# Second attention: K and Q from one 64-row matmul per image, K made channel by channel and turned

## The edit

The function for both attentions is split in two. The first attention stays as it was. In the second, one matrix WKQ1 replaces WQ1, WK1 and BK1: its upper 64 rows hold (Wk, Wq) for the first image, its lower 64 rows (Wq, Wk) for the second. One matmul per image, 64 rows in and 128 out, gives K of the first image and Q of the first in bank aP, and Q of the second and K of the second in bank bP. VectorE makes K in two halves, with bias and relu in one instruction each; TensorE turns K (four transposes), and ScalarE copies it out of PSUM. ScalarE makes Q in two halves, which end up with the two images swapped; `linear_context` places its blocks accordingly. The first attention's function loses only branches that it did not take.

```diff
+    "WKQ1": np.block([[Wk.T, Wq.T], [Wq.T, Wk.T]])
-    "WQ1": twice(Wq.T), "WK1": twice(Wk.T), "BK1": np.broadcast_to(np.tile(bk, 2), (P, P))
...
+    xsP, aP, bP, ktP = m.PS[2], m.PS[3], m.PS[4], m.PS[7]
+    up, low = slice(0, C), slice(C, P)
...
 # TensorE
                 i, two, _, _ = chunk(k, u, 1)
-                if live(i) and layer == 0:
-                    pe.wait_ge(s.ek, i + 1)
+                if live(i):
+                    pe.wait_ge(s.k0, i + 1)
+                    pe.wait_ge(s.k1, i + 1)
                     if after(i, 1):
                         pe.wait_ge(s.ekt, i)
                     for t in range(T):
                         mm = nc.tensor.transpose(ktP[:, t * P:(t + 1) * P], ek[two][:, t * P:(t + 1) * P], m.w("I"))
                     mm.then_inc(s.ktp, 1)
                 i, two, _, _ = chunk(k, u, 2)
                 if live(i):
                     pe.wait_ge(s.xs, i + 1)
-                        if after(i, 1):
-                            pe.wait_ge(s.kb, i)
-                        for t in range(T):
-                            mm = nc.tensor.matmul(kP[:, t * P:(t + 1) * P], xs_side[two][:, t * P:(t + 1) * P], wk,
-                                                  start=True, stop=True)
-                    mm.then_inc(s.k, 1)
                     if after(i, 1):
-                        pe.wait_ge(s.eq, i)
-                    nc.tensor.matmul(qP[:, :], wq, xs_at(i, two), start=True, stop=True).then_inc(s.q, 1)
+                        pe.wait_ge(s.q0, i)
+                        pe.wait_ge(s.k1, i)
+                    nc.tensor.matmul(aP[:, :], m.w("WKQ1")[up, :], xs[two][up, :], start=True, stop=True)
+                    nc.tensor.matmul(bP[:, :], m.w("WKQ1")[low, :], xs[two][low, :], start=True, stop=True).then_inc(s.kq, 1)
...
 # ScalarE: rstd of i + 4, then
-                    act.wait_ge(s.kb, i + 1)
-                    nc.scalar.activation(ekT[two], ek[two], ACT.Relu).then_inc(s.ekt, 1)
                     act.wait_ge(s.xsp, i + 1)
                     nc.scalar.activation(xs[two], xsP[:, :], ACT.Copy).then_inc(s.xs, 1)
+                    act.wait_ge(s.ktp, i + 1)
+                    nc.scalar.copy(ekT[two], ktP[:, :]).then_inc(s.ekt, 1)
-                    act.wait_ge(s.q, i + 1)
-                    nc.scalar.activation(eq[:, cols(i)], qP[:, :], ACT.Relu, bias=m.w("bq1")).then_inc(s.eq, 1)
+                    act.wait_ge(s.kq, i + 1)
+                    nc.scalar.activation(m.A[up, cols(i)], bP[up, :], ACT.Relu, bias=m.w("bq1")[up, :]).then_inc(s.q1, 1)
+                    act.wait_ge(s.k0, i + 1)
+                    nc.scalar.activation(m.A[low, cols(i)], aP[low, :], ACT.Relu, bias=m.w("bq1")[low, :]).then_inc(s.q0, 1)
...
 # VectorE: stats of i + 5, center of i + 4, copy of kx of i, then
-                        nc.vector.tensor_tensor(tiles(ek[two]), tiles(kP[:, :]),
-                                                m.w("BK1").unsqueeze(1).to_broadcast([P, T, P]), ALU.add).then_inc(s.kb, 1)
+                    dve.wait_ge(s.kq, i + 1)
+                    if after(i, 2):
+                        dve.wait_ge(s.ktp, i - 1)
+                    nc.vector.tensor_scalar(ek[two][up, :], aP[up, :], m.w("bk1")[up, :], 0.0, ALU.add,
+                                            ALU.max).then_inc(s.k0, 1)
+                    dve.wait_ge(s.q1, i + 1)
+                    nc.vector.tensor_scalar(ek[two][low, :], bP[low, :], m.w("bk1")[low, :], 0.0, ALU.add,
+                                            ALU.max).then_inc(s.k1, 1)
...
 # linear_context
-                    head[q, :].rearrange("p (a f) -> p a f", f=P)[:, :, h * C:(h + 1) * C],
+                    head[q, :].rearrange("p (a f) -> p a f", f=P)[:, :, (1 - h) * C:(2 - h) * C],
```

More of the change, by code:

```diff
@@ L36 @@
 TOL = 2.0 ** -21
-WFIRST = [("I", P), ("PARTS", 6 * T), ("bq0", 1), ("bk0", 1), ("gnw", 1), ("gnb", 1), ("bq1", 1), ("br1", 1),
+WFIRST = [("I", P), ("PARTS", 6 * T), ("bq0", 1), ("bk0", 1), ("gnw", 1), ("gnb", 1), ("bq1", 1), ("bk1", 1), ("br1", 1),
           ("gamma", 1), ("beta", 1), ("one", 1), ("eps6", 1), ("eps5", 1)]
-WREST = [("CEN", P), ("CRW", 2 * E), ("G8", P), ("AVG", P), ("DIF", P), ("WQ0", P), ("WK0", P), ("WV0T", C), ("BV0", C), ("WQ1", P),
-         ("WK1", P), ("BK1", P), ("WV1", P), ("BV1", P), ("WR1", P), ("HEAD", C), ("I2", C), ("VT", P), ("WX", P)]
+WREST = [("CEN", P), ("CRW", 2 * E), ("G8", P), ("AVG", P), ("DIF", P), ("WQ0", P), ("WK0", P), ("WV0T", C), ("BV0", C), ("WKQ1", P),
+         ("WV1", P), ("BV1", P), ("WR1", P), ("HEAD", C), ("I2", C), ("VT", P), ("WX", P)]
 MCOLS = [("WE", E // 2 * C), ("RW", 2 * E), ("RB", T * 2 * E), ("PRI", T * 2 * E), ("SEL", 2 * (E // 2) * P),
@@ L316, in turn_norm, with attention_softmax @@
     return TurnParts(turn=turn, stats=stats, combine=combine, center=center, rstd=rstd, scale=scale)
[L319 to L332, removed]
+def attention_softmax(nc, m, x, out, wpk):
+    s = m.sems("a0", *TURN_SEMS, "xin0", "xin1", "xsp", "xs", "k", "q", "mk", "mq", "ek", "eq", "ktp", "ekt", "kx", "kxs")
+    cut = Carver(m.A)
+    cut(out.tables.end)
     xst = [cut(CH) for _ in range(2)]
-    side = turn_side(m, cut, wide)
+    side = turn_side(m, cut)
     ek = [cut(CH) for _ in range(2)]
     ekT = [cut(CH) for _ in range(2)]
-    xs_side = [cut(CH) for _ in range(2)]
-    out.kx = cut(NCH * D)
-    out.cut = cut
+    out.kx = cut(NCH * C)
     xsP, kP, qP, ktP, kxP = m.PS[2:7]
     norm = turn_norm(nc, m, s, side, m.w("eps6"))
-    wk, wq = m.w(f"WK{layer}"), m.w(f"WQ{layer}")
-    def xs_at(i, par):
-        return m.Y[:, cols(i)] if layer == 0 else xs_side[par]
     def kx_at(par):
-        return kxP[:, par * P:par * P + D] if layer == 0 else m.PS[5 + par][:, 0:D]
+        return kxP[:, par * P:par * P + C]
     with nc.Block() as block:
@@ L356, in load @@
                     sp.wait_ge(s.tok, i - 1)
-                src = x_chunk(x, k, u, 0) if layer == 0 else m.X[:, cols(i)]
-                sp.dma_start(xst[two], src).then_inc((s.xin0, s.xin1)[two], 16)
-                if layer == 0 and isinstance(i, int) and i == 1:
+                sp.dma_start(xst[two], x_chunk(x, k, u, 0)).then_inc((s.xin0, s.xin1)[two], 16)
+                if isinstance(i, int) and i == 1:
                     sp.dma_start(m.W[:, WFIRST_N:], wpk[:, WFIRST_N:]).then_inc(m.w_rest, 16)
-                if layer == 0 and isinstance(i, int) and i == 2:
+                if isinstance(i, int) and i == 2:
                     sp.dma_start(out.tables.mw, out.mpk).then_inc(out.mw_in, 16)
@@ L367, in _, with step @@
             pe.wait_ge(m.w_in, 16)
+            def step(k, u):
+                i, two, four, _ = chunk(k, u, 0)
+                if live(i):
+                    pe.wait_ge(s.ekt, i + 1)
+                    if after(i, 2):
+                        pe.wait_ge(s.kxs, i - 1)
+                    for t in range(T):
+                        for h in range(2):
+                            c = t * P + h * C
+                            mm = nc.tensor.matmul(kx_at(two)[h * C:(h + 1) * C, :], ekT[two][:, c:c + C],
+                                                  side.xT[four][:, c:c + C], start=(t == 0), stop=(t == T - 1))
+                    mm.then_inc(s.kx, 1)
+                i, _, four, _ = chunk(k, u, 3)
+                if live(i):
+                    pe.wait_ge(s.norm, i + 1)
+                    if after(i, 1):
+                        pe.wait_ge(s.xs, i)
+                    for t in range(T):
+                        mm = nc.tensor.transpose(xsP[:, t * P:(t + 1) * P], tiles(side.xT[four])[:, t, :], m.w("I"))
+                    mm.then_inc(s.xsp, 1)
+                i, two, _, _ = chunk(k, u, 1)
+                if live(i):
+                    pe.wait_ge(s.ek, i + 1)
+                    if after(i, 1):
+                        pe.wait_ge(s.ekt, i)
+                    for t in range(T):
+                        mm = nc.tensor.transpose(ktP[:, t * P:(t + 1) * P], ek[two][:, t * P:(t + 1) * P], m.w("I"))
+                    mm.then_inc(s.ktp, 1)
+                i, two, _, _ = chunk(k, u, 2)
+                if live(i):
+                    if isinstance(i, int) and i == 0:
+                        pe.wait_ge(m.w_rest, 16)
+                    pe.wait_ge(s.xs, i + 1)
+                    if after(i, 1):
+                        pe.wait_ge(s.ek, i)
+                    nc.tensor.matmul(kP[:, :], m.w("WK0"), m.Y[:, cols(i)], start=True, stop=True).then_inc(s.k, 1)
+                    if after(i, 1):
+                        pe.wait_ge(s.eq, i)
+                    nc.tensor.matmul(qP[:, :], m.w("WQ0"), m.Y[:, cols(i)], start=True, stop=True).then_inc(s.q, 1)
+                i, two, _, half = chunk(k, u, 6)
+                if live(i):
+                    pe.wait_ge((s.xin0, s.xin1)[two], 16 * (half + 1))
+                    norm.turn(pe, i, two, xst[two])
@@ new lines, in _, with step @@
+            steps(pe, 6, step)
+        @block.scalar
+        def _(act):
```

(139 more changed lines are left out.)

## What the kernel has to compute

```python
x = x + _L0_conv_ref(_ln_c(x), ...)              # first attention (softmax)
t = t + _L0_ffn_ref(_ln_t(t), ...)               # experts
x = x + _L1_conv_ref(_ln_c(x), ..., 8)           # second attention (linear)
t = t + _L1_ffn_ref(_ln_t(t), ...)               # recurrence

def _ln_c(v, eps=1e-06):                         # over the 64 channels
    m = jnp.mean(v, axis=1, keepdims=True)
    s = jnp.var(v, axis=1, keepdims=True)
    return (v - m) / jnp.sqrt(s + eps)

def _L1_conv_ref(x, Wk, bk, Wq, bq, Wv, bv, Wr, br, head_count):
    k = jax.nn.relu(_conv1x1(x, Wk, bk).reshape(B, head_count, hk, N))
    q = jax.nn.relu(_conv1x1(x, Wq, bq).reshape(B, head_count, hk, N))
    v = _conv1x1(x, Wv, bv).reshape(B, head_count, hv, N)
    context = jnp.einsum('bhkn,bhvn->bhkv', k, v)
    attended = jnp.einsum('bhkv,bhkn->bhvn', context, q)
    return _conv1x1(attended.reshape(B, Cv, H, W), Wr, br)
```

## Baseline

| | |
|---|---|
| time, median of 3 runs | 804.49 us (802.79 to 806.59) |
| the profiled execution | 805.25 us, its span 803.5 us |
| mean granted TensorE clock | 0.946 |
| TensorE busy | 690.9 us (86%) |
| VectorE busy | 647.0 us (81%) |
| ScalarE busy | 472.6 us (59%) |
| GpSimd busy | 449.7 us (56%) |

### Its profile

The page is one execution under the profiler, slowest core; times in us unless marked ns, Lnnn a source line. Parts: engine busy times, 40 slices in busy tenths (PEclk is TensorE's granted clock), DMA queues, the critical chain, the costliest instruction groups (busy, mean ns, idle before and its releaser), DMA issues. The chain is left out here.

```text
span 803.5 us, 17264 instructions
## 1 busy us (share of the span) xinstructions
PE 690.9 (86%) x4149; PEld 400.0 (50%) x4176; DVE 647.0 (81%) x1898; ACT 472.6 (59%) x1040; POOL 449.7 (56%) x903
## 2 busy tenths in 40 slices
PE   5999997588599999999999887999995899967980
PEld 3666664224444444343343225777763455536860
DVE  4999997699778878878788755777755999978987
ACT  3666664047777777777774212666660556556980
POOL 3555553433577767777777734666530666650570
PEclk9999999699799999999999996999995999998995
DMA  5222210004444445444443202222200544420019
GB/s 187 69 67 77 65 53 1 27 18 131 115 131 124 113 132 131 131 114 121 128 123 88 53 1 97 76 78 78 78 16 36 193 165 183 170 92 1 1 48 371
DMA packets 40672, 78.00 MB, mean 97 GB/s; under 512 B 5424, under 2 KB 5552, under 8 KB 40496
## 3 DMA queue, kind: packets, MB, share of 16 engines
q1 hardware_dynamic: 40624, 77.46, 30.5%
HBM read 18.71 MB, written 16.78 MB: 44 GB/s over the span
## 5 line engine op out<-in xcount | busy, mean ns | idle before, releaser
L314 POOL TENSOR_TENSOR YA<-YA 128x512 f32<-128x512 f32 x96 | 100.1, 1042 | 105.2 <-DVE YA L301 75.7
L1062 DVE TENSOR_TENSOR YA<-PS,YA 128x512 f32<-128x512 f32 x192 | 125.4, 683 | 20.7 <-PE PS L964 15.7
L268 DVE BATCH_NORM_STATS2 YA<-PS 128x6 f32<-128x64 f32 x768 | 109.3, 214 | 35.2 <-PE PS L260 34.5
L984 PE MATMUL PS<-YA 128*64 128x512 f32 x512 | 123.8, 605 | 0.0
L907 ACT ACTIVATE YA<-YA,small 64x256 f32 (+1 forms) x128 | 107.6, 840 | 4.6 <-DVE small L719 1.3
L846 POOL TENSOR_TENSOR YA<-YA 128x512 f32<-128x512 f32 x64 | 81.5, 1276 | 41.1 <-ACT YA L897 41.1
L305 ACT ACTIVATE YA<-YA,W 128x8 f32<-128x8 f32 x96 | 28.6, 298 | 82.9 <-POOL YA L288 82.9
L260 PE MATMUL PS<-W,YA 128*128 128x128 f32 x384 | 62.3, 289 | 16.8 <-DMA YA<-x_dram 8.8
L260 PEld LDWEIGHTS PS<-W,YA 128*128 128x128 f32 x384 | 48.7, 149 | 53.4 <-issue 42.3
L897 ACT COPY YA<-PS 128x512 f32<-128x512 f32 x64 | 37.6, 588 | 54.7 <-PE PS L984 52.3
L964 PE MATMUL PS<-YA 128*128 128x512 bf16 x171 | 62.0, 385 | 8.7 <-DVE YA L1062 3.2
(11 more groups left out here) (191 smaller groups left out, 1558.2 us busy)
## 6 DMA issues: line engine op xcount, KB each, us to landing
YA<-x_dram SPq DMA_DIRECT2D x64, 256.0 KB, 2.8
X<-YA SPq DMA_DIRECT2D x64, 256.0 KB, 2.3
YA<-YA SPq DMA_DIRECT2D x128, 128.0 KB, 2.4
YA<-X SPq DMA_DIRECT2D x32, 256.0 KB, 2.3
x_scratch<-YA SPq DMA_DIRECT2D x32, 256.0 KB, 2.2
out_dram<-X SPq DMA_DIRECT2D x16, 512.0 KB, 5.0
W<-wpk_dram SPq DMA_DIRECT2D x1, 1032.0 KB, 6.4
YA<-mpk_dram SPq DMA_DIRECT2D x1, 778.0 KB, 6.0
```

Of the source, the lines that this page charges most:

```text
L268: ins = nc.vector.bn_stats(side.st[par][:, 6 * g:6 * (g + 1)], side.tok[par][:, g * C:(g + 1) * C])
L314: nc.gpsimd.tensor_tensor(views(side.xT[four]), views(side.xT[four]), groups(side.rstd[par]), ALU.mult).then_inc(s.norm, 1)
L984: mm = nc.tensor.matmul(moP[h * C:(h + 1) * C, :], mw("WE")[:, e * C:(e + 1) * C], xg[2 * e + h], start=False, stop=(e == E // 2 - 1), ski ...
L1062: nc.vector.tensor_tensor(xg[q], gbD[q % 2][:, :], dup[four][q % 2], ALU.mult).then_inc(s.xgd, 1)
```

## On the chip

Change in run time: +1.3%.

The changed kernel takes 816.49 us (median of 4 runs, 814.98 to 818.0) against 805.31 us: ratio 1.0133, 95% interval 1.0116 to 1.0151. It is 11 us slower; 801.0 us, in a range of 794.5 to 810, was predicted. The profiled execution took 814.98 us with a span of 813.2, at a mean granted clock of 0.947 (0.946 before), so the clock is not the reason.

What follows compares the result with a forecast made beforehand. VectorE was to replace TensorE as the limit of the second attention's chunks, at 3.26 us busy and 3.28 a chunk. Saving 0.11 us in each of 32 chunks gains 3.5 us, predicting 801.0 us, range 794.5 to 810.

Steps and rivals of the forecast that it cites:

- TensorE was the limit before: Second attention's 32 chunks: TensorE busy for all 3.40 us of a chunk's window, VectorE for 2.57, ScalarE for 2.21.
- the two matmuls of 64 rows overlap: Second attention, TensorE: matmuls on separate row halves of the array run together, so the pair costs 0.86 us.
- turning K costs about half a microsecond of TensorE: Second attention, TensorE: the four transposes of K take at most 0.60 us a chunk.
- a pair of matmuls behind the stage: Existing 64-row pair: four records take 1.12 us, against 1.22 for two records of one 128-row matmul; taken as evidence of overlap.
- a chunk 3.28 us: Second attention: expected time of a chunk after the change, 0.11 us less than before.
- a ring of waits of one chunk: VectorE's last K, transposes, next pair, ScalarE's Q, that K: 3.0 us plus four handoffs, some VectorE idle time likely.
- VectorE 3.26 us a chunk: Second attention: VectorE's 2.57 us busy plus about 0.69 makes it the limit, just under the old one.
- TensorE would need about 3.1 us a chunk: Second attention: pair 0.86 plus transposes at most 0.60 is 1.46 us, replacing 1.76 for K and Q.
- 32 x: Second attention's 32 chunks at 0.11 us less each: 3.5 us gained, nearly all on the path.
- The strongest way to the other side: Row halves do not overlap: TensorE needs 3.95 us a chunk, kernel ends 18 us later, about 822 us; slower overall 0.23.

## Looking back

### Why the prediction was wrong

**The cause of the slower kernel is that K and Q come in halves that lie in different partitions of two banks, so VectorE and ScalarE handle each in two instructions, each as long as a whole one, with waits between the engines.** With K and Q from four 64 x 64 matmuls instead, the same four transposes, and one whole instruction each on VectorE and ScalarE without those waits, the kernel took 801.6 us where the changed one took 816.5 and the one before 805.3 to 805.6.

Right: that TensorE was the limit before (busy for all of a chunk's 3.39 us), that the two matmuls of 64 rows overlap (they start 0.01 us apart), and that turning K costs about half a microsecond of TensorE.

The overlap was luck in part. The prediction took it from a pair of matmuls behind the stage whose four records took 1.12 us, and said that this pair splits the columns as well as the rows. In the kernel's code both of these read partitions 0 to 63, so they use the same rows of the array and split the columns only; they say nothing of halves split by rows.

Wrong, first and the largest term: the waits between the engines. The prediction gave a chunk 3.28 us, VectorE's sum of 3.26 and 0.02 for idle time. It had priced a ring of waits of one chunk (K's second half, turn, pair, Q, K) at 3.0 us plus handoffs and expected some idle time from it, but put no size on it. That ring took 3.36 us where the pipeline empties. The ring that binds before that spans two chunks and goes through centering, GpSimd's scaling and combining, ScalarE's rstd, its copies of x and of the turned K, Q's first half, K's second half and the statistics: 7.28 us, 3.65 a chunk. Its closing link is the new wait of K's second half for Q's first. With this wait and its counterpart (Q's second half for K's first) taken away, and nothing else, the kernel took 810.3 in place of 816.5 us. So the two waits hold 6 of the 11 us.

Wrong, second: "VectorE 3.26 us a chunk". The term was 0.69 us for each of the two halves, on top of busy times, less the 0.69 of the addition. Without these two waits VectorE still took 3.47 us a chunk, with no idle time. The forecast lacked 0.2 us, of two kinds. An instruction with bias and relu takes 0.73 to 0.76 us. And neighbours overlapped by some hundredths to a tenth of a microsecond before, while the second half, which starts at partition 64, neither starts before the first has ended nor lets the statistics start before it has, and the centering behind them comes late too. With that instruction on the upper partitions and reading the first half's bank (and the second image's K left out) it followed after 0.67 us in place of 0.76, the statistics after 0.66 in place of 0.79, and the centering after 1.05 in place of 1.18. The Trainium skill ("VectorE: DVE Perf Modes", section "Two Vector instructions with no wait between them") has a model in which an instruction is held until all earlier ones have finished when what it reads starts in another quadrant (32 partitions) than the first operand of the last instruction that read the same memory, or its output in another than the last output there. Worked out for this code the model holds these three (second half, statistics, and centering by the column that it reads from SBUF), and the trace agrees.

Wrong, third: that TensorE would need about 3.1 us a chunk. With the two waits away and VectorE's second half on the upper partitions, TensorE was busy for 79.79 of 80 us and took 3.29 us from pair to pair. The term that was too small is the pair: 1.06 us in place of the 0.86 of one matmul of 128 rows; the turn of the next chunk behind it took 0.59 and not 0.53. Why is not shown. So the change freed only 0.1 us of TensorE a chunk, and even this kernel, in which neither the ring nor VectorE sets the pace, took 806.7 us, the same as the kernel before (806.0). With four tiles, which occupy 1.02 us, TensorE alone set the chunk at 3.25 us.

Wrong, fourth: that "32 x" the difference of a chunk is the sum. When the pipeline empties, the last three chunks took 10.5 us in place of 8.5, and from the last chunk's K to the reduction behind the loop passed 4.40 us in place of 3.40. This is 3.0 of the 11 us; without the two waits 2.7 of them stay, so the 5 us that this kernel still lost are these 2.7 and about 0.08 us a chunk of VectorE's own length. The turn of K in the chain is not what costs there: with four tiles it is in the chain too, and the end took only 0.15 us more than before the change (8.60 and 3.43 us). There the halves and their waits are gone.

The strongest way to the other side that the prediction named, matmuls that do not overlap, did not happen; its 822 us has nothing to do with the measured 816.5. What could have been read beforehand: by the prediction's own sum VectorE ended 0.13 us under the old limit of 3.39, so any link to another engine's queue had to show.

One thing stays open: the kernel with four tiles undid the halves and the waits at once and placed TensorE's waits ahead of the turn. What whole instructions give with the waits kept, and what that order gives, no run shows.

### What to carry to other kernels

Packing two matmuls into halves of the array can save TensorE's time (here 0.1 us of a chunk's 3.39), but count what it does to those who read the result: an operation on 64 partitions cost VectorE and ScalarE here as much as one on 128 (0.73 to 0.76 against 0.75 us, 0.68 against 0.69). Choose the tiles so that what one engine reads lies in one bank over all partitions (here four tiles in place of two). When a change brings an engine close to the limit (here within 0.13 us of 3.39), follow the waits through the queues of all engines over more than one step: a wait for another engine's instruction is a wait for all that stands in front of it there.

### What the runs showed of the hardware

- Four float32 matmuls of 64 x 64 on the four quarters of the array, 512 columns, started within 0.02 us of each other and occupied TensorE for 1.02 us; two of 64 rows and 128 columns started 0.01 us apart and occupied it for 1.06; one of 128 rows took 0.86 before.
- Two VectorE instructions back to back, 512 columns from PSUM: 0.66 to 0.67 us from start to start if the second starts at the same partition, 0.76 to 0.79 if not.
- VectorE and ScalarE reading different halves of the partitions of one bank, 0.3 us of it at the same time, did not slow each other: 0.76 and 0.69 us, as with the waits.
- ScalarE's copy of the turned K, moved behind Q's first half, cost 13 us (829.7 against 816.5 us), more than the change itself.
